# Flamingo block with a mixture-of-depths FFN: where the token ranking runs, and when three of four batches are chosen

**Profile.** One profiled execution on the slowest core, in us unless ns is written; L12 is line 12 of the kernel. 1 busy time (PEld: TensorE's weight loads), 2 busy tenths in 40 slices (PEclk: granted clock), 3 DMA queues, 4 the chain that ended last, 5 costly groups with the idle time before them and its releaser, 6 DMA issues. The chain is left out here.

```text
span 1495.7 us, 19427 instructions
## 1 busy us (share of the span) xinstructions
PE 1348.0 (90%) x6486; PEld 1103.0 (74%) x6487; DVE 960.8 (64%) x1410; ACT 720.3 (48%) x1370; POOL 650.3 (43%) x436
## 2 busy tenths in 40 slices
PE   1299999999998169999999899999999999999997
PEld 0288777778776147777777788888888888888886
DVE  7989999999787677777777524265563256145312
ACT  4889999999677444444444332242322122122210
POOL 3457777776543322222222344344443434344442
PEclk9999999999999589999999999999999999999999
DMA  5667676765432422222222063333333343333331
GB/s 197 211 197 250 234 247 241 247 218 182 155 127 99 141 71 57 57 57 57 56 56 56 19 193 99 85 85 98 99 90 107 84 112 84 104 93 96 101 84 57
DMA packets 179711, 183.28 MB, mean 123 GB/s; under 512 B 6040, under 2 KB 153536, under 8 KB 179648
## 3 DMA queue, kind: packets, MB, share of 16 engines
q1 hardware_dynamic: 177344, 174.11, 37.6%
q0 software_dynamic: 2304, 8.39, 1.6%
HBM read 146.82 MB, written 35.65 MB: 122 GB/s over the span
## 5 line engine op out<-in xcount | busy, mean ns | idle before, releaser
L638 POOL TENSOR_TENSOR w_rest<-w_staged,w_top 128x2048 fp32r<-128x2048 f32 x72 | 331.8, 4609 | 582.1 <-ACT w_top L634 582.1
L634 ACT ACTIVATE w_top<-w_staged 128x2048 fp32r<-128x2048 f32 x72 | 137.8, 1913 | 232.8 <-PE ps_d L1538 124.0
L602 PE MATMUL ps_o<-w_hi,a_hi 128*128 128x512 f32 x512 | 203.9, 398 | 3.4 <-issue 3.0
L602 PE MATMUL ps_o<-w_hi,a_lo 128*128 128x512 f32 x512 | 204.0, 398 | 0.0
L602 PE MATMUL ps_o<-w_lo,a_hi 128*128 128x512 f32 x512 | 200.7, 392 | 0.0
L1511 DVE TENSOR_TENSOR o_lo<-act_t,o_hi 128x512 f32 x32 | 142.8, 4462 | 36.3 <-ACT o_hi L1455 36.3
L602 PEld LDWEIGHTS ps_o<-w_hi,a_hi 128*128 128x128 f32 x512 | 96.7, 189 | 25.2 <-issue 6.9
L1198 PE MATMUL ps_proj<-h_hi,w_top 128*128 128x512 f32 x256 | 107.2, 419 | 6.5 <-DVE w_rot L1120 5.8
L602 PEld LDWEIGHTS ps_o<-w_hi,a_lo 128*128 128x128 f32 x512 | 96.4, 188 | 20.1
L602 PEld LDWEIGHTS ps_o<-w_lo,a_hi 128*128 128x128 f32 x512 | 96.7, 189 | 19.0
L1518 DVE TENSOR_TENSOR x_t<-x_t,ps_d 128x512 f32 x32 | 22.0, 687 | 133.3 <-PE ps_d L1538 133.3
(11 more groups left out here) (288 smaller groups left out, 3097.2 us busy)
## 6 DMA issues: line engine op xcount, KB each, us to landing
x_ring<-in_x_dram SPq DMA_DIRECT2D x32, 512.0 KB, 5.6
x_ahead<-in_x_dram SPq DMA_DIRECT2D x32, 512.0 KB, 3.3
hidden_dram<-x SPq DMA_DIRECT2D x32, 512.0 KB, 4.3
out_dram<-x SPq DMA_DIRECT2D x32, 512.0 KB, 3.8
w_staged<-in_L_ffn_w_gate_dram SPq DMA_DIRECT2D x32, 512.0 KB, 4.3
w_staged<-in_L_ffn_w_up_dram SPq DMA_DIRECT2D x32, 512.0 KB, 5.5
w_staged<-in_L_ffn_w_down_dram SPq DMA_DIRECT2D x32, 512.0 KB, 4.5
c_ahead<-in_ctx_dram SPq DMA_DIRECT2D x26, 512.0 KB, 5.5
```

The source lines that it names most:

```text
L602: last = pe.matmul(ps_o[i][:, cols], left[i][:, k, :], right[w][:, k, cols], start=n % (3 * KB) == 0, stop=n % (3 * KB) == 3 * KB - 1)
L634: act.activation(self.hi[slot][:, :, :], self.staged[slot][:, :, :], ACT.Copy).then_inc(self.hi_ready, 1)
L638: pool.tensor_tensor(self.lo[slot][:, :, :], self.staged[slot][:, :, :], self.hi[slot][:, :, :].bitcast(F32), ALU.subtract).then_inc(self. ...
```

**Old kernel.**

| | us |
|---|---|
| median of 3 runs | 1498.26 (1497.09 to 1500.75) |
| the profiled execution's own time | 1497.43 |
| its span in the profile | 1495.7 |
| TensorE busy | 1348.0 (90%) |
| VectorE, ScalarE, POOL busy | 960.8, 720.3, 650.3 |

**Computes.**

```python
x = x + tanh(g0) * quantised_product(layernorm(x), ctx)         # x: (4, 1024, 1024), fp8-like blocks of 128
h = layernorm(x)                                                # from here the FFN branch
scores = einsum('btd,d->bt', h, w_router)                       # (4, 1024)
_, idx = top_k(scores, 128)                                     # 128 of 1024 tokens of each batch
idx = sort(idx)
sel = h[b, idx]                                                 # 512 rows in all
# on the 512 rows: rms norm, q/k/v with RoPE of pos = idx, causal attention,
# output product, gated MLP of 4096, mixed by sigmoid(score) and written back
out = x + tanh(g1) * h.at[b, idx].set(gated)
```

**Patch.** POOL does the comparisons of the three ranked batches (three of four units), ScalarE still counts, and VectorE does the ties of all units and one whole unit a step (comparison and count in one instruction). There are four units a step, so the 24 units take six steps (25 to 30). The three batches are chosen, placed and located in the steps and on TensorE between the last products; the last batch's scores are spread and ranked in two halves of its row, the first beside the last products and at the end of the first block. Constants, the vectors and the first two weight blocks are loaded in the last steps, in buffers laid over the first stage's first weight set; POOL splits three batches' facts there, and the last base row is stored in the second block. The last batch's rows are centred, scaled and turned in halves. The first two weight blocks are rounded in parts, of which the last two of the second block's low part run in attention. Cut to its core:

```diff
+def pieces_of(g, c, first, end):
     at = c * P
-    dve.tensor_scalar(above[:, at:], score_row[:, at:], own, None, ALU.is_gt)
-    if c:
-        dve.tensor_scalar(above[:, :at], score_row[:, :at], own, None, ALU.is_ge)
-    return dve.scalar_tensor_tensor(tie, score_row[:, at:at + P], own, g.before[:, :], ALU.is_equal, ALU.mult, accum_out=g.ranks[:, b, c, 1:2])
-def count(act, g, b, c, above):
-    return act.activation(above, above, ACT.Copy, accum_out=g.ranks[:, b, c, 0:1])
+    if end <= at:
+        return [(first, end, ALU.is_ge)]
+    if first >= at:
+        return [(first, end, ALU.is_gt)]
+    return [(at, end, ALU.is_gt), (first, at, ALU.is_ge)]
+def own_score(g, b, c):
+    return g.token_facts[:, SCORE, b * g.NT + c:b * g.NT + c + 1]
...
+def compare(pool, g, b, c, score_row, above, first, end):
+    for lo, hi, above_by in pieces_of(g, c, first, end):
+        last = pool.tensor_scalar(above[:, lo - first:hi - first], score_row[:, lo:hi], own_score(g, b, c), None, above_by)
+    return last
...
+def compare_and_count(dve, g, b, c, score_row, above, first, end, col=0):
+    for n, (lo, hi, above_by) in enumerate(pieces_of(g, c, first, end)):
+        ones = g.choose.ones[:, 0:1].broadcast_to([P, hi - lo])
+        last = dve.scalar_tensor_tensor(above[:, lo - first:hi - first], score_row[:, lo:hi], own_score(g, b, c), ones, above_by, ALU.mult,
+                                        accum_out=g.ranks[:, b, c, col + 3 * n:col + 3 * n + 1])
+    return last
+def tie_up(dve, g, b, c, score_row, tie):
+    return dve.scalar_tensor_tensor(tie, score_row[:, c * P:(c + 1) * P], own_score(g, b, c), g.before[:, :], ALU.is_equal, ALU.mult, accum_out=g.ranks[:, b, c, 2:3])
...
+def mark_chosen(dve, g, b):
+    c, S = g.choose, g.choose.S
+    dve.tensor_reduce(c.rank[:, b, :], g.ranks[:, b, :, :], AX, ALU.add).then_inc(S["ranked"], 1)
+    dve.wait_ge(S["ranked"], b + 1)
+    dve.tensor_scalar(c.chosen[:, b, :], c.rank[:, b, :], float(K_SEL), None, ALU.is_lt).then_inc(S["chosen"], 1)
+def make_one_hot(dve, g, b, ps_place):
+    c, S = g.choose, g.choose.S
+    NT = g.NT
+    dve.wait_ge(S["placed"], b + 1)
+    dve.scalar_tensor_tensor(c.place_at[:, b, :], ps_place[:, :NT], 1.0, c.chosen[:, b, :], ALU.add, ALU.mult).then_inc(S["place_at"], 1)
+    dve.wait_ge(S["place_at"], b + 1)
+    if b >= 2:
+        dve.wait_ge(S["located"], b - 1)
+    dve.tensor_tensor(c.one_hot[b % 2][:, :, :], c.place[:, :].unsqueeze(1).broadcast_to([P, NT, K_SEL]),
+                      c.place_at[:, b, :].unsqueeze(2).broadcast_to([P, NT, K_SEL]), ALU.is_equal).then_inc(S["hot"], 1)
...
+def read_found(dve, g, b, ps_facts):
+    c, S = g.choose, g.choose.S
+    here = slice(b, b + 1)
+    dve.wait_ge(S["located"], b + 1)
+    dve.tensor_reduce(c.pos[:, here], ps_facts[:, 0:2], AX, ALU.add).then_inc(S["pos_found"], 1)
+    dve.tensor_reduce(c.found[:, b, :], ps_facts[:, 2:FACTS].rearrange("p (i n) -> p n i", i=3), AX, ALU.add).then_inc(S["row_found"], 1)
+    dve.wait_ge(S["pos_found"], b + 1)
+    dve.tensor_tensor(g.idx[:, here], c.pos[:, here], c.batch_first[:, here], ALU.add).then_inc(S["idx_found"], 1)
...
         RANKED = B - 1
-        PER_STEP = RANKED * NT // NT
-        SPREAD_AT = {RANKING + b * NT // PER_STEP: b for b in range(RANKED)}
-        SPREAD_AT[TILES + 1] = B - 1
+        UNITS = RANKED * NT
+        PER_STEP = 4
+        SPREAD_AT = {RANKING + 2 * b: b for b in range(RANKED)}
+        HALVES = {RANKING + NT // 2: slice(RANKING, RANKING + NT // 2), TILES: slice(RANKING + NT // 2, TILES)}
+        CHOSEN_IN = {RANKING + 2 * b + 4: b for b in range(RANKED)}
         score_rows = [(c_ahead, c_in[0])[b % 2] for b in range(B)]
-        spare = c_in[1][:, :].bitcast(BF16)
-        above = (c_q[:, :], spare[:, :T])
-        tie = spare[:, T:T + P]
-        def ranked_in(r):
-            return range((r - RANKING - 1) * PER_STEP, (r - RANKING) * PER_STEP) if RANKING < r <= TILES else ()
+        spare, spare_x = c_in[1][:, :].bitcast(BF16), x_ahead[:, :].bitcast(BF16)
+        above = (c_q[:, :], spare[:, :T], spare_x[:, :T])
+        own_above, tie = spare_x[:, T:2 * T], spare[:, T:T + P]
+        def units_in(r):
+            if RANKING < r <= TILES - 2:
+                return range((r - RANKING - 1) * PER_STEP, (r - RANKING) * PER_STEP)
+            return range(UNITS, UNITS + NT // 2) if r == TILES - 1 else ()
...
+                def mark_units(units):
+                    for u in units:
+                        if not is_own(u):
+                            b, c, n = u // NT, u % NT, shared_before(u)
+                            pool.wait_ge(S["row_copied"], b * 2 + 2 if b < RANKED else 2 * RANKED + 1)
+                            if n == 0:
+                                pool.wait_ge(S["c_turned"], TILES)
+                                pool.wait_ge(S["x_stats"], TILES)
+                            if n >= 3:
+                                pool.wait_ge(S["counted"], n - 2)
+                            compare(pool, g, b, c, score_rows[b], above[n % 3], 0, width_of(u)).then_inc(S["compared"], 1)
...
+                    mark_units(units_in(r))
+                    if r == TILES:
+                        pool.wait_ge(S["batch_scored"], RANKED + 2)
+                        for n, c in enumerate(FIRST_HALF_ON_POOL):
+                            pool.wait_ge(S["counted"], SHARED - 2 + n)
+                            compare(pool, g, RANKED, c, g.shared_row, first_marks[n], 0, T // 2).then_inc(g.choose.S["compared"], 1)
+                    if r == RANKING:
+                        pool.wait_ge(S["products"], RANKING)
+                        set_consts(pool, nc, g)
+                    if r == RANKING + 2:
+                        pool.wait_ge(S["batch_scored"], RANKED)
+                        split_facts(pool, g, 0, slice(0, RANKING))
...
+                    if r in CHOSEN_IN:
+                        b = CHOSEN_IN[r]
+                        dve.wait_ge(S["counted"], shared_before((b + 1) * NT))
+                        dve.wait_ge(S["tied"], (b + 1) * NT)
+                        mark_chosen(dve, g, b)
+                    if RANKING < r < TILES - 1:
+                        own_unit(units_in(r)[0])
+                    if r == TILES - 2:
+                        make_one_hot(dve, g, 0, ps_place[0])
+                    if r == TILES - 1:
+                        make_one_hot(dve, g, 1, ps_place[0])
+                        read_found(dve, g, 0, ps_facts[0])
+                    if r == TILES:
+                        read_found(dve, g, 1, ps_facts[1])
+                        make_one_hot(dve, g, 2, ps_place[1])
...
+                dve.wait_ge(S["batch_scored"], RANKED + 2)
+                unread = xq[0][:, :].bitcast(BF16)
+                for n in range(2):
+                    compare_and_count(dve, g, RANKED, NT // 2 + n, g.shared_row, unread[:, n * T // 2:(n + 1) * T // 2], 0, T // 2)
+                read_found(dve, g, 2, ps_facts[2])
...
+    def first_lo(self, pool, slot, i):
+        some = slice(i * 2, (i + 1) * 2)
+        pool.wait_ge(self.hi_ready, slot + 1)
+        last = pool.tensor_tensor(self.lo[slot][:, some, :], self.staged[slot][:, some, :], self.hi[slot][:, some, :].bitcast(F32), ALU.subtract)
+        if i == 3:
+            last.then_inc(self.lo_ready, 1)
...
+                pool.wait_ge(U.S["x1_stored"], 16 * TILES)
+                for t in ON_POOL:
+                    compare(pool, g, LAST, t, score_row, above[t][:, :], T // 2, T).then_inc(S["compared"], 1)
                 for b in range(LAST):
                     gather(b)
+                invert(0, slice(0, LAST))
+                split_facts(pool, g, 1, slice(LAST * NT, B * NT))
                 gather(LAST)
-                g.weights.round_lo(pool, 0, 0)
+                invert(1, slice(LAST, B))
+                for i, (m, quarter) in enumerate(((0, 2), (0, 3), (1, 0), (1, 1))):
+                    pool.wait_ge(S["hi_kept"], i + 1)
+                    g.weights.first_lo(pool, m, quarter)
...
+                for t in range(NT):
+                    if t not in ON_POOL:
+                        compare_and_count(dve, g, LAST, t, score_row, above[t][:, :], T // 2, T, 1).then_inc(S["tied"], 1)
+                    if t >= NT // 2:
+                        tie_up(dve, g, LAST, t, score_row, tie[t - NT // 2][:, :]).then_inc(S["tied"], 1)
+                dve.wait_ge(S["tied"], NT + NT // 2 - 2)
+                dve.wait_ge(S["counted"], 4)
+                mark_chosen(dve, g, LAST)
+                centre(0)
+                make_one_hot(dve, g, LAST, ps_place)
+                centre(1)
+                read_found(dve, g, LAST, ps_facts)
+                centre(2)
+                keep(0)
+                keep(1)
+                centre(3)
+                centre(4)
+                keep(2)
```

(190 more changed lines are left out.)

399 lines of the change are left out of this document (200 added, 199 removed).

**After the run.** The kernel now needs 1.6% more time.

| | before | after |
|---|---|---|
| median of 4 runs, us | 1498.62 (1497.09 to 1500.75) | 1522.51 (1521.45 to 1523.60) |
| ratio | | 1.0158, 95% interval 1.0141 to 1.0176 |
| profiled execution, us | 1497.43 | 1521.45 |
| its span, us | 1495.7 | 1519.7 |
| POOL busy, us | 650.3 | 725.2 |

The account below looks back on a forecast made before the run. It took the chain from last x1 eviction to first projection, 58.6 us with TensorE on almost only small work, as the bound; 22 gained there - 6 in ranking + 2 in attention = 18 us, 1498.3 to 1480, range 1469 to 1493.

Parts of the forecast that it names:

- the term for ranking beside the products: In the ranking steps: POOL's comparisons at 1.2 to 1.9 us each stretch six steps by 1 us each, 6 us lost.
- 6.3 us of its idle time: POOL's idle time ahead of its eight x_inv products of 1,898 ns, each product followed by three comparisons in the changed order.
- the gain forecast: Between the last x1 eviction and the first projection product, 58.6 us before: projection near 520.5, 22 us gained.
- the three early gathers: The gathers other than the last batch's, at 512.08 us before: claimed to go out near 497 and be off the path.
- its 2 us: In attention: about 2 us come back, because half of the second weight remainder is already done.
- The other side: In the ranking steps: POOL's comparisons of 2.5 us make each of seven steps grow 4 us, 1504 us; slower 0.06.
- The stall of VectorE: Part of the slower case: POOL's comparisons stall VectorE's two-operand work, and VectorE's half comparisons stall too.

**Why the prediction was wrong.**

The forecast was 1480 us and the kernel took 1522.5. The step that failed is the term for ranking beside the products: POOL's comparisons cost too little in it, and what they would hold up was put at 1 us a step.

**The main cause: POOL's comparisons are 9.4 us of serial work in each ranking step.** The prediction put a 1,024-column comparison on POOL at 1.2 to 1.9 us, taken from POOL's product of the same width (1,898 ns), and expected each of six steps to grow by 1 us, 6 us in all. A comparison took 3.1 us, and the seven steps between the evictions of tiles 24 and 31 grew from 84.0 to 121.0 us: 36.9 us. That is more than the whole loss of 24 us; the stage behind it gave 14.3 us back. With these comparisons cut to 128 columns, 0.6 us each, in the same places, with their waits (and with narrower counts on ScalarE), the steps took 91.8 us and the kernel 1491.4; with them back on VectorE and all the rest of the change kept, the kernel took 1497.7 us instead of 1522.5.

**Why POOL's idle time did not take them: they stand in a closed loop.** The prediction named POOL's order and 6.3 us of its idle time, which is that before one product alone (over the seven steps POOL was idle 48 of 84.0 us), but not what waits behind the comparisons: the x1 mean waits behind the comparisons, ScalarE's squares wait for the mean (28.0 us in four steps), the magnitudes for rounding x stand behind the squares on ScalarE, VectorE's rounding of x stands behind its score product, which waits for the squares, and POOL's dequantisation waits for the rounding, idle 2.9 us. So POOL's two idle pieces in a step could take none of the work that stands at the step's end. Spreading the three comparisons over the step gave 12.4 us back (1510.1 us), with POOL then busy 102.2 of 110.4 us in the seven steps. Of the two misses, price and loop, the price weighs more: without the 9.4 us the loop is some 10 us long, and with three comparisons at the prediction's own price it would come to 13.6 to 15.7 us. That is an estimate from the step of 440.46 to 459.92 us; the first three of these steps took 13.3 us each before.

**TensorE's clock fell too, and the prediction had no term for it.** In the seven steps the granted clock was 1.00 before and 0.86 after. It fell after TensorE's pauses: no product ran from 424 to 428 us, and from 428 to 432 us the clock was 0.50, the lower of its two levels (1.2 GHz). TensorE was busy 87.2 us for 406 records, against 78.1 us for 373. POOL's two waits in that same step end on ScalarE and VectorE and not on TensorE, so the slow clock reads as a result of the loop there. No run held the clock, so what it added by itself is open. With the comparisons 128 columns wide it was 0.96, and with them on VectorE 0.92.

**The tail fell 7.6 us short of the gain forecast.** Last eviction to first projection was predicted at 36.6 us and took 44.2 (58.6 before). Most of it is again POOL: the four half comparisons and a part of a weight remainder stand ahead of the last tile's mean, which came 8.9 us after the start of the eviction (518.38 to 527.25) instead of 1.4 us (483.92 to 485.29). With only the steps' comparisons cut to 128 columns and the half ones left on POOL, the tail took 42.6 us; with the half ones on VectorE as well as the steps' full ones it took 35.9 us.

That last figure is near the forecast's 36.6 us in part by luck. The prediction had the three early gathers off the path and 5 us from the choice of the last batch to its gather. It took 8.9 us in the changed kernel, and 8.8 us with the steps' comparisons on VectorE. The early gathers went out only behind POOL's comparisons of the tail (at 540.22 us, 21.8 us after the eviction, where 13 were forecast), and VectorE's first centring waited 3.11 us for their rows, ahead of the last batch's one-hot. Against this, the gather to the projection took 11.7 us and 10.9 us, where 13 were forecast. No run moved the centring or the gathers, so what that wait costs the whole is not shown.

**The comparison work was not free on VectorE either.** With four units a step VectorE was busy 38.1 us in 43.9, against 32.2 in 39.7 before, and the seven steps took 107.0 us. 7.2 us of that came from one step of 20.2 us with another cause, which the prediction did not have: TensorE placed the first batch's rows behind the 14th product of a tile, and waited there 7.9 us for a score row's copy that ScalarE makes last in the step before. With the placing moved behind the 44th product as well, the kernel took 1493.3 us, 0.3% under the kernel before. In the kernel as changed the same move left 1520.6 us, so this wait is no cause of the measured loss beyond some 2 us.

**Attention gave its 2 us back, and the MLP lost more.** From the first projection product to the first of attention's output product took 314.6 us before and 312.8 after, 1.8 us less, as the prediction had it:

```profile
L1538 PE MATMUL ps_a<-o_hi,w_top x64: 389/389/486, 857.1 to 947.1; 128*128 128x512 f32 x64
L1786 PE MATMUL ps_a<-o_hi,w_top x64: 387/392/483, 875.4 to 966.1; 128*128 128x512 f32 x64
```

What it did not have is that the products behind them got slower. The output product took 0.7 us more, and the MLP 5.0 us more (from its first product to its last, 524.5 us before and 529.5 after), so that the stretch as a whole lost 3.9 us. From the groups of 1100 to 1400 us, before and after, two of the three kinds of product are slower, at the same granted clock of 1.00:

```profile
L1538 PE MATMUL ps_a<-h_lo,w_top 128*128 128x512 f32 x152 | 59.1, 389 | 0.0
L1538 PE MATMUL ps_a<-h_hi,w_rest 128*128 128x512 f32 x152 | 59.1, 389 | 0.0
```

```profile
L1786 PE MATMUL ps_a<-h_lo,w_top 128*128 128x512 f32 x157 | 61.6, 392 | 0.0
L1786 PE MATMUL ps_a<-h_hi,w_rest 128*128 128x512 f32 x156 | 61.6, 395 | 0.0
L1786 PE MATMUL ps_a<-h_hi,w_top 128*128 128x512 f32 x157 | 61.0, 389 | 0.0
```

In these 300 us 1,312 products are recorded instead of 1,326, in the changed kernel and in each of the five variants of it. The change lays the weight and h buffers at other addresses, and no line of the MLP's arithmetic differs; that the addresses are the reason wasn't tried.

**The other side was named, but too light.** The prediction's own way to a slower kernel was comparisons of 2.5 us and steps longer by 4 us, 1504 us, and slower had a chance of 0.06. Long comparisons on POOL were the cause indeed, with 3.1 us each and 5.3 us a step (36.9 over seven). The stall of VectorE that it named beside them is not what happened: VectorE was busy 66.3 us in the seven steps after and 64.8 before. No row of the kernel before had a wide comparison on POOL; a price taken from another operation should have made the range wider.

**What to carry to other kernels.**

Before moving work to an engine with idle time, find what its idle time waits for: if that hangs on the same engine's next result, the work is added to the period of the loop, wherever the engine looks free. Price an operation on the engine that is to run it; the price taken from another operation of the same width was off by 1.6 to 2.6 times here. And keep short results that others wait for (here the 0.2 us mean) ahead of long work that nobody needs yet.

**What the runs showed of the hardware.**

- A comparison of fp32 scores with a per-partition scalar, written in bf16, took POOL 0.60 us for 128 columns, 1.56 us for 512 and, in two instructions, 3.1 us for 1,024. VectorE's took 0.28 us, 0.48 us and, in one instruction, 0.75 us. POOL's own fp32 product of two tensors took 1.90 us for 1,024. The Trainium skill, GPSIMD Engine Reference, section Engine selection, calls one-input work on this engine "roughly line-rate" and two-input work about 2 times slower than VectorE. This trace does not agree for this comparison: one input was slower than two on POOL, and 3.2 times slower than VectorE at 512 columns, and here the measurement decides.
- Where POOL's weight remainder ran beside it, a VectorE operation on two SBUF inputs (512 columns, a step of the angles' range reduction) took 4.97 us in the kernel before. In the same kernel its like took 0.69 us at 553.91 us, after the remainder, and in the kernel after it took 0.69 us, where POOL was idle at that time:

```profile
544.47 5.09 POOL L638 TENSOR_TENSOR w_rest<-w_staged,w_top 128x2048 fp32r<-128x2048 f32 x1 [12.53 <-ACT w_top L634]
545.14 4.97 DVE L1108 SCALAR_TENSOR_TENSOR probs<-w_rot,turned_qk 128x512 f32<-128x512 f32 x1
```

  The Trainium skill, SBUF — State Buffer, section Summary: rules for kernel authors, says that two such operations exclude each other and the later one waits; these rows agree. In the ranking steps VectorE's rounding of x, on two SBUF inputs, stayed at 1.22 us, but it ends before POOL's comparisons begin, so those steps do not test that rule.
